# Longer matmul bursts in a bias loop, and overlapped borders between the stages behind it

## What was changed

Bursts of layer three hold eight blocks instead of four; the rings `h1` and `h2` grow from 4 to 6 and from 8 to 12 blocks in a new tensor `ring`, and the tensors that share its space move. ScalarE prepares the next piece's sums and bounds together at block 9 of 16. The first two score tiles (`sims`) are issued ahead of the last burst, and the last head's bias is saved during attention. The constant `cb3` is added when a head's bias is saved, not in every softmax tile. Splitting the MLP weights into a high and a low part moves from the end of the loop into attention. Three of the eight output projections stand among the last transposes, in other PSUM banks. The small product for the output bias stands before the last MLP blocks. Query/key projections alternate with the first eight value products, and the second attention's scores with the other eight. The diff, cut to its core:

```diff
 CHUNKS, PAIRS = 8, 32
...
-AHEADQ, AHEAD1 = 2, 6
-HRING, H2RING, BURST, ZRING = 4, 8, 4, 3
+AHEADQ, AHEAD1 = 2, 8
+HRING, H2RING, BURST, ZRING = 6, 12, 8, 3
+Y_BANK = (0, 1, 4, 5, 0, 1, 4, 5)
...
-        h1h, h1l = sb("h1h", [P, 4, HALF], fp32r), sb("h1l", [P, 4, HALF], fp32r)
...
         with ExitStack() as first_half:
             BT, m1, m2 = (first_half.enter_context(nc.sbuf_tensor(name, shape, fp32)) for name, shape in (
                 ("BT", [P, G, HALF]), ("m1", [P, CT, 4 * C]), ("m2", [P, FT, C])))
+            ring = first_half.enter_context(nc.sbuf_tensor("ring", [P, 6, N], fp32))
         xs2 = sb("xs2", [P, T, CT, 2, HALF], fp32r)
...
+        h1h, h1l = sb("h1h", [P, 4, HALF], fp32r), sb("h1l", [P, 4, HALF], fp32r)
+        qk3 = sb("qk3", [P, 2, N], fp32r)
...
-        h2 = [big[:, i + i // 4 * 4, :] for i in range(H2RING)]
+        h1 = [big[:, 4 + i, :] for i in range(4)] + [ring[:, 4 + i, :] for i in range(2)]
+        h2 = [big[:, i + i // 4 * 4, :] for i in range(8)] + [ring[:, i, :] for i in range(4)]
...
-        prob = [big[:, 10 + i // 2, HALF * (i % 2):HALF * (i % 2 + 1)] for i in range(4)]
+        prob = [ring[:, 4 + i // 2, HALF * (i % 2):HALF * (i % 2 + 1)] for i in range(4)]
...
                                    ALU.add).then_inc(z1_added, 1)
-            for n in range(4):
+            def split_weights(n):
...
                 pr = prob[u % 4].rearrange("p (i j) -> p i j", j=J)
                 pool.wait_ge(sum_inverted, u + 1)
                 pool.tensor_tensor(pr, pr, srec[u % 2][:, :].unsqueeze(2).to_broadcast((P, NK, J)), ALU.mult).then_inc(normed, 1)
+                if u in (6, 9):
+                    split_weights(u // 3 - 2)
+            split_weights(2)
+            split_weights(3)
...
             for m in range(PAIRS * G):
                 act.wait_ge(z2_ready, m + 1)
                 if m >= H2RING:
-                    act.wait_ge(l3_done, m // BURST - 1)
+                    act.wait_ge(l3_done, (m - H2RING) // BURST + 1)
                 relu2(m)
                 if m // PIECE + 1 < 2 * G:
-                    if m % PIECE == 7:
+                    if m % PIECE == 9:
                         first_sums(m // PIECE + 1)
-                    if m % PIECE == PIECE - HRING:
                         first_bounds(m // PIECE + 1)
-                n = m // PIECE - G
-                if m % PIECE == 1 and 0 <= n < 8:
-                    if n == 0:
-                        act.wait_ge(ld_late, 16 * 5)
+            act.wait_ge(ld_late, 16 * 5)
+            act.wait_ge(l3_done, PAIRS * G // BURST)
+            for u in range(G + 2):
+                if 2 <= u < 10:
+                    n = u - 2
...
                     act.activation(dst, src, ACT.Identity).then_inc(whi_ready, 1)
-            for u in range(G + 2):
                 if u < G:
                     act.wait_ge(shifted, u + 1)
...
                 act.activation(part[n % PARTS][0], bank(2 * (n % 2), 2), ACT.Identity, bias=v(("bq", "bk")[which], t % CT)).then_inc(f_hi, 1)
+                save_value(n)
                 if n == 3:
...
-            for n in range(2 * NK):
-                if turning(n - 2):
-                    max_high(0)
...
+            for n in range(NK, 2 * NK):
+                save_value(n)
+            max_high(0)
             for s in range(SLOTS):
                 if turning(s + AHEAD_MAX):
...
+            def save_bias(g):
+                dve.wait_ge(l3_done, PAIRS // BURST * (g + 1))
+                dve.tensor_scalar(BT[:, g, :], zb, v("cb3"), None, ALU.add).then_inc(bias_saved, 1)
...
                             dve.wait_ge(z2_ready, m - HRING + 1)
                         bound1(m)
                 g = (m - AHEAD1 + 1) // PAIRS - 1
-                if g >= 0 and (m - AHEAD1 + 1) % PAIRS == 0:
-                    dve.wait_ge(l3_done, PAIRS // BURST * (g + 1))
-                    dve.tensor_copy(BT[:, g, :], zb).then_inc(bias_saved, 1)
-            dve.wait_ge(bias_saved, G + 1)
+                if 0 <= g < G - 1 and (m - AHEAD1 + 1) % PAIRS == 0:
+                    save_bias(g)
             shape = (P, NK, J)
             for u in range(G + 1):
+                if u == 2:
+                    save_bias(G - 1)
                 if u < G:
                     sim = bank(u % 2).rearrange("p (i j) -> p i j", j=J)
...
                     pr = prob[(u - 1) % 4].rearrange("p (i j) -> p i j", j=J)
                     dve.wait_ge(exped, u)
                     dve.tensor_reduce(ssum[(u - 1) % 2][:, :], pr, AX.X, ALU.add).then_inc(sum_found, 1)
-                if u < G:
-                    dve.wait_ge(max_found, u + 1)
-                    dve.tensor_scalar(smax[u % 2][:, :], smax[u % 2][:, :], v("cb3"), None, ALU.add).then_inc(max_moved, 1)
                 if u >= 1:
                     dve.wait_ge(sum_found, u)
...
                 if u < G:
...
-                    dve.wait_ge(max_moved, u + 1)
-                    dve.scalar_tensor_tensor(prob[u % 4].rearrange("p (i j) -> p i j", j=J), sim, v("cb3"),
-                                             smax[u % 2][:, :].unsqueeze(2).to_broadcast(shape), ALU.add, ALU.subtract).then_inc(shifted, 1)
+                    dve.wait_ge(max_found, u + 1)
+                    dve.tensor_tensor(prob[u % 4].rearrange("p (i j) -> p i j", j=J), sim,
+                                      smax[u % 2][:, :].unsqueeze(2).to_broadcast(shape), ALU.subtract).then_inc(shifted, 1)
...
                 if i % FT == 1 and i > FT:
                     finish_mlp(i // FT - 1)
+            dve.wait_ge(bo_ready, 1)
+            dve.tensor_tensor(bo[:, :], bank(5)[:, 0:CT], v("b_out", 0, CT), ALU.add).then_inc(bo_saved, 1)
             finish_mlp(T - 1)
...
-            dve.wait_ge(bo_ready, 1)
-            dve.tensor_tensor(bo[:, :], bank(7)[:, 0:CT], v("b_out", 0, CT), ALU.add).then_inc(bo_saved, 1)
...
             for n in range(2 * T):
...
                 if n > 0 and n % BURST == 0:
                     if n % PAIRS == BURST:
                         pe.wait_ge(bias_saved, n // PAIRS + 1)
+                    if n == PAIRS * G:
+                        pe.wait_ge(h2_ready, n - 1)
+                        pe.wait_ge(q_copied, T)
+                        sims(0)
+                        sims(1)
                     pe.wait_ge(h2_ready, n)
                     for i in range(n - BURST, n, 2):
                         last = layer3(i)
                     last.then_inc(l3_done, 1)
...
-            pe.wait_ge(h2_ready, PAIRS * G)
-            pe.wait_ge(bias_saved, G + 1)
...
-            sims(0)
-            sims(1)
+            def project(r):
+                n, ct = r // CT, r % CT
+                b, hf = n // 2, n % 2
+                if r == 0:
+                    pe.wait_ge(ld_late, 16 * 5)
+                if r < 2:
+                    pe.wait_ge(shifted, G - 1 + r)
+                elif r >= 4:
+                    pe.wait_ge(x1_ready, r - 3)
+                pe.wait_ge(o_saved, 3 if r in (2, 3) else CT * (b + 1))
+                for kt in range(CT):
+                    last = pe.matmul(bank(Y_BANK[r]), outw[:, kt, P * ct:P * (ct + 1)], ao[:, CT * b + kt, HALF * hf:HALF * (hf + 1)],
+                                     start=(kt == 0), stop=(kt == CT - 1))
+                last.then_inc(y_ready, 1)
             for u in range(G):
                 if u + 2 < G:
                     sims(u + 2)
...
                 for i in range(4):
                     last = pe.transpose(bank(2 + u % 2)[:, P * i:P * (i + 1)], prob[u % 4][:, P * i:P * (i + 1)], ident[:, :])
                 last.then_inc(aT_ready, 1)
+                if u >= G - 3:
+                    project(u - G + 3)
             values(T - 1)
...
+            for r in range(3, CT * T):
+                project(r)
...
                 if f == 0:
                     pe.wait_ge(xhi_ready, CT * (n + 1))
                     pe.wait_ge(xlo_ready, CT * (n + 1))
-                if i >= 4:
+                if i < 2:
+                    pe.wait_ge(x1_ready, 5 + i)
+                elif i < 4:
+                    pe.wait_ge(aT_saved, G + i - 3)
+                else:
                     pe.wait_ge(hid_saved, i - 3)
                 for kt in range(CT):
...
                 n, f = i // FT, i % FT
                 if f == 0 and n >= 2:
                     pe.wait_ge(x2_ready, CT * (n - 1))
+                elif f == 0:
+                    pe.wait_ge(x1_ready, CT * T)
...
                                          start=(f == 0 and a + b == 0), stop=(f == FT - 1 and a == 1))
...
-            pe.wait_ge(x1_ready, 2 * T)
             pe.wait_ge(wlo_ready, 4)
+            wv = wqkv[:, :, :].rearrange("p t (k n) -> p t k n", k=3)
             for i in range(T * FT + 2):
                 if i < T * FT:
                     hidden(i)
+                if i == T * FT:
+                    pe.wait_ge(x2_ready, CT * (T - 1))
+                    for ct in range(CT):
+                        for kt in range(CT):
```

(65 more changed lines are left out.)

## What the kernel has to compute

```python
bias = jnp.sign(pos) * jnp.log1p(jnp.abs(pos))
bias = jax.nn.relu(bias @ cpb_w1 + cpb_b1)
bias = jax.nn.relu(bias @ cpb_w2 + cpb_b2)
bias = (bias @ cpb_w3 + cpb_b3).reshape(b, GROUPS, H * W, Hd * Wd)
sim = jnp.einsum('bhid,bhjd->bhij', qh, kh) + bias
attn = jax.nn.softmax(sim, axis=-1)
out = jnp.einsum('bhij,bhjd->bhid', attn, vh)
...
out = jnp.einsum('bchw,oc->bohw', out, out_w) + out_b[None, :, None, None]
x = x + out
h1 = jax.nn.gelu(jnp.einsum('bchw,oc->bohw', xn2, mlp_w1) + mlp_b1[None, :, None, None], approximate=False)
x = x + jnp.einsum('bchw,oc->bohw', h1, mlp_w2) + mlp_b2[None, :, None, None]
...
qkv = xf @ W_qkv + b_qkv          # second layer: 8 heads, 1024 queries x 1024 keys
attn = softmax(q k^T * SCALE); res = (attn @ v) @ W_out + b_out + xf
```

## Where the time went without the edit

| what | value |
|---|---|
| profiled execution, its time / span of the trace | 1302.48 us / 1300.0 us |
| PE, ACT, DVE, POOL busy | 95%, 65%, 62%, 54% of the span |
| chain that ended last: PE's share | 91% |
| layer two, L987: busy, one matmul | 485.0 us, 590 ns |
| layer three, L996: busy, one matmul | 246.2 us, 598 ns |
| ScalarE's ReLU of a block, L551, even / odd blocks | 1023 / 1109 ns |
| bound on VectorE L754 / add on GpSimd L445 | 1215 / 1910 ns |
| 820 to 882 us (first attention): PE busy, granted clock | 49.48 of 62 us, 0.94 |
| 988 to 1028 us (queries, keys, values): PE busy, granted clock | 35.09 of 40 us, 0.92 |

### One profiled run, no edit

One profiled execution on the slowest core, in us unless ns is written; L12 is line 12 of the kernel. 1 busy time (PEld: TensorE's weight loads), 2 busy tenths in 40 slices (PEclk: granted clock), 3 DMA queues, 4 the chain that ended last, 5 costly groups with the idle time before them and its releaser, 6 DMA issues.

```text
span 1300.0 us, 25469 instructions
## 1 busy us (share of the span) xinstructions
PE 1240.4 (95%) x10548; PEld 524.6 (40%) x10548; DVE 809.4 (62%) x1042; ACT 839.0 (65%) x1024; POOL 695.7 (54%) x391
## 2 busy tenths in 40 slices
PE   6499999999999999999999999879999899999998
PEld 3332222222222222222222222555885555555553
DVE  6766666666666666666666666664232477777773
ACT  4667777778777787777777777446442255555553
POOL 3366666666666666666666666530000046666664
PEclk9589999999999999999999999999999999999999
DMA  2340110110111011011011010000002612322212
GB/s 75 97 141 2 34 34 1 34 34 2 33 34 29 6 34 33 2 34 34 2 34 33 12 23 2 1 1 1 1 1 105 227 26 59 72 69 60 60 35 77
DMA packets 22506, 51.65 MB, mean 40 GB/s; under 512 B 5622, under 2 KB 10870, under 8 KB 22264
## 3 DMA queue, kind: packets, MB, share of 16 engines
q1 hardware_dynamic: 20084, 43.74, 12.0%
q10 hardware_dynamic: 2308, 6.30, 1.9%
HBM read 36.64 MB, written 11.15 MB: 37 GB/s over the span
## 4 chain that ended last, share of the span: by engine, by line
PE 91%; DVE 4%; ACT 2%; POOL 1%; issue 1%; DMA 1%; ACTq 0%; SPq 0%; POOLq 0%; DVEq 0%
PE ps L987 34%; PE ps L996 18%; PE ps L1172 6%; PE ps L978 6%; PE ps L1202 5%; PE ps L1213 5%; PE ps L1110 3%; PE ps L1097 3%; PE ps L1223 2%; PE ps L1138 2%; PE ps L1148 1%; PE ps L1081 1%; PE ps L1264 1%; DVE big L701 1%; PE ps L1047 1%
## 5 line engine op out<-in xcount | busy, mean ns | idle before, releaser
L987 PE MATMUL ps<-big,w 64*64 64x512 f32 x4096 | 485.0, 590 | 0.1
L551 ACT ACTIVATE big<-ps 128x1024 f32<-128x1024 f32 x256 | 261.9, 1023 | 174.9 <-PE ps L987 174.9
L760 DVE TENSOR_SCALAR big<-big 128x1024 f32<-128x1024 f32 x256 | 179.9, 703 | 264.2 <-POOL big L445 264.2
L445 POOL TENSOR_TENSOR big<-qpad 128x1024 f32<-128x1024 f32 x128 | 244.5, 1910 | 147.3 <-PE ps L987 71.5
L754 DVE TENSOR_TENSOR big<-qpad,ps 128x1024 f32<-128x1024 f32 x256 | 311.1, 1215 | 7.9 <-ACT ps L530 5.4
L445 POOL TENSOR_TENSOR big<-qpad,V 128x1024 f32<-128x1024 f32 x128 | 244.5, 1910 | 129.3 <-PE ps L987 72.2
L551 ACT ACTIVATE big<-ps,vec 128x1024 f32<-128x1024 f32 x256 | 283.8, 1109 | 0.4 <-PE ps L987 0.2
L996 PE MATMUL ps<-big,w3s 128*32 128x512 f32 x2048 | 246.2, 598 | 1.2 <-ACT big L551 1.2
L987 PEld LDWEIGHTS ps<-big,w 64*64 64x64 f32 x4096 | 146.6, 133 | 207.3 <-issue 113.4
L849 DVE TENSOR_REDUCE amax<-ps 128x1 f32<-128x1024 f32 x128 | 154.7, 1211 | 44.3 <-PE ps L1172 42.9
L477 POOL TENSOR_TENSOR big<-big 128x1024 f32<-128x1024 f32 x32 | 76.5, 2392 | 100.4 <-ACT big L651 60.8
(11 more groups left out here) (170 smaller groups left out, 1215.8 us busy)
## 6 DMA issues: line engine op xcount, KB each, us to landing
raw<-s_f SPq DMA_DIRECT2D x32, 512.0 KB, 6.0
h1l<-k_d SPq DMA_DIRECT2D x33, 128.0 KB, 3.6
h1h<-q_d ACTq DMA_DIRECT2D x33, 128.0 KB, 4.2
X<-in_x SPq DMA_DIRECT2D x2, 1024.0 KB, 6.3
q_d<-XN SPq DMA_DIRECT2D x4, 512.0 KB, 3.8
k_d<-XN SPq DMA_DIRECT2D x4, 512.0 KB, 4.2
q_d<-big SPq DMA_DIRECT2D x4, 512.0 KB, 3.9
k_d<-big SPq DMA_DIRECT2D x4, 512.0 KB, 5.3
```

The lines of the kernel that those rows point to most:

```text
L445: pool.tensor_tensor(h1[m % HRING].rearrange("p (y a b) -> p y a b", y=2, b=W), u.unsqueeze(2).to_broadcast(shape), a[:, :, HALF // W * hf ...
L551: act.activation(h2[m % H2RING], z2[m % ZRING], ACT.Relu, bias=v("cb2") if m % 2 else 0.0).then_inc(h2_ready, 1)
L760: dve.tensor_scalar(h1[m % HRING], h1[m % HRING], 0.0, None, ALU.max).then_inc(h1_ready, 1)
L987: last = pe.matmul(z2[m % ZRING][CH * y:CH * (y + 1), HALF * x:HALF * (x + 1)], w2[CH * x:CH * (x + 1), :], h1[m % HRING][CH * x:CH * (x + ...
```

## Forecast, written ahead of the run

The prediction took TensorE to bound the loop over 512 blocks. Its terms, 16 + 2.5 - 1 + 4.5 + 3.5 = 25.5 us, led from 1301.55 to about 1276 us, between 1267 and 1288.

## Timing with the edit

Change in run time: -1.8%.

The changed kernel takes 1278.17 us (median of four runs, 1277.48 to 1279.23) against 1301.99 for the kernel before on the same chip: 23.8 us less, ratio 0.9818 with a 95% interval of 0.9801 to 0.9835. The profiled execution took 1279.23 us, the slowest of the four; its span is 1277.3.

A forecast was written before the change was run, and what follows sets the result against it.

The forecast's parts named there:

- The loop: Loop over 512 blocks: bursts of eight leave 64 of 128 visits to layer three, at 0.25 us each 16 us less.
- ScalarE's lag over eight blocks: Loop: ScalarE's lag not hidden behind three PSUM buffers, 45 us lost against 26 won, 1321 us; held unlikely, slower 0.03.
- Scores in the last burst: Border from loop to attention: softmax of the first tile starts while layer three still runs, saving about 2.5 us.
- Weight splits in attention: Attention: the weight splits moved there on ScalarE and GpSimd give back about 1 us.
- Three of eight projections among the transposes: Before the MLP: three projections (5.2 us) move between transposes, ScalarE's eight normalisations then set the MLP's start; 4.5 us saved.
- TensorE's clock: Borders: a lowered TensorE clock after new idle times could cost 2 to 4 us; not in the sum.
- Queries, keys and values: After the MLP: projections alternating with eight values take as long but leave only eight values ahead of the scores; 3.5 us saved.

## Review

### Why the prediction was right in sum, and where its steps missed

The main cause of the 23.8 us is the number of changes between 128x32 and 64x64 tiles of TensorE's array. With bursts of four put back and all else as changed, the kernel took 1295.35 us against 1278.17; with bursts of two 1326.59. With the same matmuls and waits, but the next pair's offset put into the middle of each burst, it took 1297.28: 63 more visits, and 18.4 us more in the loop of its trace. The price of a visit to layer three is 0.25 to 0.29 us in all three.

- **The loop, predicted 16 us.** The profile before gave 0.13 us on entering and 0.12 on leaving a burst, times 64. The period went from 11.70 to 11.44 us for eight blocks, 16.6 us in all, and putting bursts of four back cost 17.2. Right, by the mechanism named.
- **ScalarE's lag over eight blocks, the rival that would have cost 45 us.** It was held to be covered by three PSUM buffers. The loop's chain after has no wait in it; right. The lag shows once, at the loop's end, where TensorE waits 0.3 us for a ReLU ahead of the first scores.
- **Scores in the last burst, predicted 2.5 us.** This step, whose size came from no row, failed: some 0.8 us was gained (the lead grew from 0.4 + 16.6 to 17.8 us at the first transposes). The softmax was to start while layer three still ran, but only VectorE's part did. ScalarE's program waits for the end of layer three ahead of its whole attention loop, for the sake of weight splits that begin at the third tile, and its table load of 1.28 us comes behind that wait. With the wait moved to the third tile the exponential came at 804.88 instead of 808.42 us and the first transposes 2.3 us earlier in the trace; the kernel's time, 1276.74 us, does not set it apart.
- **Weight splits in attention, predicted to cost 1 us.** From the first to the last transposes it took 47.1 us before and 46.9 after, two projections included; with these put behind the transposes it took 47.8. One split does stand on the chain, GpSimd's at 829.95 us for 2.33. Against it the addition of `cb3` is gone, which stood on the chain before with 0.22 us in tile after tile. What each is worth was not separated.
- **Three of eight projections among the transposes, predicted 4.5 us.** The lead grew by 5.6 us up to the first MLP output, and with all projections behind the transposes again 4.9 of it were gone. Right up to that point, a little small. In the kernel's time they are worth 3.1 to 3.7 us, as they lengthen the idle gap of the next item.
- **TensorE's clock, named as a risk of 2 to 4 us and left out of the sum.** It came: after 3.56 us of idle time ahead of the MLP output the granted clock was 0.54, and eighteen matmuls took 7.11 us instead of 4.17. With filler matmuls in that gap the clock stayed at 1.00 and the MLP took 85.3 us, instead of 88.0 in this trace and 86.9 in four others with the gap open: 1.6 to 2.7 us. In this trace the MLP gives back 3.2 us, which 2.7 for the clock and 0.8 for the small bias product that moved into it account for within 0.3. The trace before already showed such stretches behind idle time, 0.54 from 877 to 882 us and 0.64 from 989.6 to 994.4; a term for it should have stood in the sum.
- **Queries, keys and values, predicted 3.5 us.** This term was too large; the gain was 2.4 us. From the end of the MLP to the end of the wait behind the projections it takes 36.2 us after and 36.25 before, with eight values more in it, as forecast, and the first score comes 2.9 us earlier against the end of the MLP, as one value stands ahead of it instead of three. But fewer values among the scores saved nothing: from the first score to the first weighting of values it took 25.7 us before (1027.1 to 1052.8) and 26.2 after (1003.8 to 1030.0). Before, a tile cost TensorE 0.47 us for its scores and 0.86 for a value, 1.33 in all, while VectorE's maximum over a tile takes 1.24: without the value, VectorE sets a pace hardly faster. And without the values TensorE waits, and behind these waits the granted clock falls: it was 0.52 from 1018 to 1028 us, against 0.99 in the same work before, and the chain holds score pairs of 1.24 us instead of 0.74. The seven traces with the new order all show 0.50 to 0.53 in this stretch. No run took this step apart, so how the loss divides between the maxima and the clock stays open.

By the traces the borders gave 5.7 us where 9.5 were forecast. The loop, two thirds of the sum, came out as worked out; among the borders, terms that were too large (the scores, the values) and a loss left out (the clock) were partly made up by projections that gave more and splits that cost less than forecast. That the sum came as near as 25.5 us forecast to 23.8 measured is in that part luck.

### To carry to other kernels

Where matmuls of two tile shapes alternate, count the changes of shape: in a chain of waits without gaps their price is the difference between the same count of matmuls at a change and in the middle of a row. When a wait is set ahead of a loop for something that a later pass needs, look at which work it holds back. Work moved off TensorE's path may leave it idle where it stood or just ahead of the next stage, and part of the gain then goes at the lower clock. Before moving matmuls out of a stage, ask which engine sets its pace without them.

### What the runs showed of the hardware

The price of a change of tile shape is the same at bursts of two, four and eight, about 0.13 us in and 0.12 us out; with no semaphore at the change it is 0.13 us in and 0.16 out. At a change the weights are loaded only as the first matmul starts, elsewhere 0.43 us ahead; whether the late load is the price was not tested. Between the offset matmuls (57 rows, 64 columns, bf16) and layer two (64 rows, 64 columns, fp32) no price shows: the offset takes 0.22 us, and 0.34 only behind a burst, and sixteen matmuls of layer two behind it take 1.72, as long as sixteen of layer three in the middle of a burst.

Useless matmuls can pay: 2.8 us of them in an idle gap that nothing else used made the MLP 1.6 to 2.7 us shorter by the traces.
